# Attention slots 8 to 23: products and normalisation of an octet behind the next maximum step, first projections half an octet later

**Trace summary.** One profiled execution on the slowest core, in us unless ns is written; L12 is line 12 of the kernel. 1 busy time (PEld: TensorE's weight loads), 2 busy tenths in 40 slices (PEclk: granted clock), 3 DMA queues, 4 the chain that ended last, 5 costly groups with the idle time before them and its releaser, 6 DMA issues.

```text
span 992.6 us, 18802 instructions
## 1 busy us (share of the span) xinstructions
PE 893.8 (90%) x7940; PEld 532.4 (54%) x7941; DVE 584.1 (59%) x1216; ACT 419.2 (42%) x523; POOL 146.5 (15%) x267
## 2 busy tenths in 40 slices
PE   5689899788889899999998999999998999998976
PEld 3466455444445455655665556645654456646645
DVE  3465787756767665556687755567646565651110
ACT  1133442223443265368333675367323775381220
POOL 3211221111112112101122211001210002010010
PEclk7699999999999799999998999999999999999989
DMA  8350000000000000010010000000000000000000
GB/s 283 106 170 2 1 2 2 1 1 1 2 2 1 1 1 1 1 44 2 1 44 1 1 1 2 17 7 1 2 22 1 1 2 2 22 1 22 1 21 25
DMA packets 15388, 20.35 MB, mean 21 GB/s; under 512 B 856, under 2 KB 13378, under 8 KB 15298
## 3 DMA queue, kind: packets, MB, share of 16 engines
q1 hardware_dynamic: 15055, 19.01, 5.8%
q10 hardware_dynamic: 243, 0.07, 0.0%
HBM read 14.88 MB, written 4.19 MB: 19 GB/s over the span
## 4 chain that ended last, share of the span: by engine, by line
PE 73%; DVE 13%; ACT 7%; issue 2%; POOL 0%; DVEq 0%; ACTq 0%
PE ps L1802 11%; PE ps L1781 10%; PE ps L1112 8%; PE ps L1055 8%; PE ps L1203 8%; PE ps L1339 8%; PE ps L1147 7%; DVE neg_max L1070 5%; ACT arena L1128 4%; PE ps L1050 3%; PE ps L1308 2%; PE ps L1116 2%; PE ps L1106 2%; DVE tile_max L1250 1%; DVE arena L1277 1%
## 5 line engine op out<-in xcount | busy, mean ns | idle before, releaser
L1070 DVE TENSOR_REDUCE neg_max<-ps 128x16 f32<-128x1232 f32 (+1 forms) x96 | 165.3, 1722 | 98.1 <-PE ps L1055 97.5
L1128 ACT ACTIVATE arena<-ps 77x1024 f32<-77x1024 f32 (+1 forms) x128 | 123.8, 1018 | 186.4 <-PE ps L1116 186.2
L1157 DVE STREAM_TRANSPOSE arena<-ps 128x512 f32<-128x512 f32 x96 | 68.4, 712 | 108.4 <-PE ps L1147 108.2
L1781 PE MATMUL ps<-arena,w 128*128 128x512 f32 x256 | 122.9, 612 | 7.8 <-ACT arena L1319 7.5
L1802 PE MATMUL ps<-w_gated,arena 128*128 128x256 f32 x512 | 115.7, 382 | 5.0 <-ACT arena L1787 5.0
L1802 PEld LDWEIGHTS ps<-w_gated,arena 128*128 128x128 f32 x512 | 95.7, 190 | 25.1 <-issue 11.2
L1128 ACT ACTIVATE arena<-ps,key_bias 77x1024 f32<-77x1024 f32 x64 | 67.6, 1105 | 83.3 <-PE ps L1116 83.2
L1112 PE MATMUL ps<-arena,k_ctx_all 32*77 32x256 f32 x1024 | 81.0, 402 | 13.1 <-DVE neg_max L1070 12.2
L1319 ACT ACTIVATE arena<-ps,affine 128x512 f32<-128x512 f32 x64 | 46.3, 774 | 102.4 <-PE ps L1308 93.2
L1781 PEld LDWEIGHTS ps<-arena,w 128*128 128x128 f32 x256 | 45.9, 193 | 56.2 <-issue 48.7
L1810 DVE TENSOR_TENSOR arena<-arena,ps 128x256 f32<-128x256 f32 x32 | 13.5, 422 | 103.6 <-PE ps L1802 100.7
(11 more groups left out here) (158 smaller groups left out, 1256.5 us busy)
## 6 DMA issues: line engine op xcount, KB each, us to landing
out<-arena SPq DMA_DIRECT2D x8, 512.0 KB, 2.9
arena<-in_x SPq DMA_DIRECT2D x4, 512.0 KB, 4.2
arena<-in_x SPq DMA_DIRECT2D x2, 1024.0 KB, 7.0
w<-in_mlp_W SPq DMA_DIRECT2D x2, 1024.0 KB, 10.7
w_gated<-in_adaLN_W SPq DMA_DIRECT2D x1, 1536.0 KB, 12.4
arena<-in_mask SPq DMA_DIRECT2D x1, 1024.0 KB, 11.8
arena<-in_adaLN_W SPq DMA_DIRECT2D x1, 768.0 KB, 13.2
w_qkv<-in_qkv_W SPq DMA_DIRECT2D x1, 768.0 KB, 8.2
```

The source lines that it names most:

```text
L1070: nc.vector.tensor_reduce(peaks[:, self.n % 2, h, :, :, 2 * m:2 * m + 2], ps[:, 0:GROUPS, 0:4 * self.keys].rearrange("p i (t s k) -> p i t ...
L1128: nc.scalar.activation(weights_e[0:self.keys, o % 2, 2 * pair:2 * pair + 2] .rearrange("p i s q -> p (i s q)"), ps[0:self.keys, 2 * pair:2 ...
L1157: nc.vector.transpose(out_t[:, o % 2], ps[:, 4, :]).then_inc(out_read.sem, 1)
L1781: last = nc.tensor.matmul(bank_of(self.unit), w_1[:, c, self.f * P:(self.f + 1) * P], xT_mlp[:, c, :], start=(c == 0), stop=(c == C - 1))
```

**Old kernel.**

- time, median of 3 runs (lowest to highest): 1000.52 us (994.96 to 1003.22)
- time of the profiled execution: 994.8 us
- its span: 992.6 us
- mean granted TensorE clock: 0.962
- TensorE matmuls busy: 893.8 us (90%)
- VectorE busy: 584.1 us (59%)
- ScalarE busy: 419.2 us (42%)
- GpSimd busy: 146.5 us (15%)

**Computes.**

```python
# layer 0
xq, xkv = _ada_ln(x_q, t_vec, Wss_q, bss_q), _ada_ln(x_kv, t_vec, Wss_kv, bss_kv)
scores = jnp.einsum('bqhd,bkhd->bhqk', q, k) / jnp.sqrt(jnp.float32(dh))
attn = jax.nn.softmax(scores, axis=-1)
out = jnp.einsum('bhqk,bkhd->bqhd', attn, v).reshape(B, Lq, H)
x = x_q + (out @ Wp + bp)
# layer 1
x = x + g_msa * self_out                      # masked self attention, rotary q and k
xc = _ln(x, normc_w) * (1 + sc_x) + sh_x
cross = _attn(qc, kc, vc, cond_kv_mask[:, None, None, :]).reshape(b, s, d) @ co_W
x = x + g_x * cross
xm = _ln(x, norm2_w) * (1 + sc_mlp) + sh_mlp
h = jax.nn.gelu(xm @ mlp_W1 + mlp_b1, approximate=True)
return x + g_mlp * (h @ mlp_W2 + mlp_b2)
```

**Modification.**

`FIRST_MLP` was the slot behind the first one of layer 1, which is 8; it becomes N, which is 24. It is read in three places. In slots 8 to 23 TensorE now issues the products of the octet before behind `max_scores` and no longer ahead of it and of the even place; VectorE normalises that octet behind the maximum's reduction and no longer ahead of it; and the first output projection of the slot stands in place 6 and no longer in place 5, so that the MLP pieces are dealt out anew around it. Slots 0 to 7 had this order already, and no work is added or taken away.

```diff
-        FIRST_MLP = slot_of[0, 0, 1] + 1
+        FIRST_MLP = N
```

**Effect.** Slower: a run takes 3.2% more time than it did.

The changed kernel takes 1029.22 us (median; 1026.11 to 1030.46), and the kernel before beside it 998.81 us: 1.0318 times the time, 95% interval 1.0281 to 1.0354. It is slower by some 30 us. 1010 us were forecast, with a range up to 1024 us; the direction was right, the size was not.

A forecast was written before the change was run, and what follows sets the result against it. TensorE, its matmuls busy 90% of the span, was taken to bound the kernel, with only its waits changing. +23 us under the exponential, -9.5 for the maximum and -3.5 from other waits gave +10 us: 1010 us, range 997 to 1024 us.

The forecast's parts named there:

- What bounds, and which side pays: Whole kernel: TensorE bounds it, its work unchanged; only waits move, the exponential's half of an octet losing, the maximum's gaining.
- The waits under the exponential: First half of each octet: 46 of 61 octets with a maximum step lose 0.5 us each, +23 us.
- the one octet behind the 0.5 us: Octet with exponential from 643.89 to 645.82: 0.43 us to the next weights load; without products, about 0.64 us of wait.
- The 2.9 us that the forecast gave as waits for the exponential before: TensorE's waits for the exponential before the change, 2.9 us: hidden now, and would not stay so.
- The gain under the reduction: Second half of each octet: products there and later normalisation remove nearly all 9.5 us of waits for the maximum.
- The 3.5 us from other waits: Other TensorE waits, such as a projection's for its normalisation or pieces whose input is then ready: 3.5 us come back.
- the forecast of +10 us: Whole kernel: the sum +23 - 9.5 - 3.5 = +10 us, for a predicted time of 1010 us.
- the range that was stated: Time of the changed kernel: 997 to 1024 us around the predicted 1010 us.

**Why the prediction was right in direction and too small.**

**The main cause of the loss.** In the kernel before, 1.07 us of products in each octet kept TensorE at work while ScalarE took the exponential that TensorE needs next. The change took them out of there, and TensorE waits: for the exponential 28.0 us and no longer 6.3, from the first octet of slot 8 to the end. Behind some of these waits its clock falls to half, which costs again. With the products alone put back ahead of the maximum step, and the rest of the change kept, the kernel took 1000.77 us, 1.0044 times the kernel before, where the whole change gave 1.0318. With the exponential cut by about 0.85 us in each octet of slots 8 to 23, half of it left out, the two orders took 988.08 us (the changed one) and 991.58 us: the loss needs an exponential that is longer than what is left to do under it.

**What bounds, and which side pays: right.** The forecast said that TensorE's work stays the same, that its waits move, and that the half of an octet under the exponential loses more than the other half gains. In one octet, with the same pieces in either kernel, TensorE waited 1.97 us in the changed kernel and 0.97 us with the products put back ahead.

**The waits under the exponential: 23 us were forecast and 26 us came, in part by luck.** The forecast took 46 of the 61 octets that still have a maximum step, at 0.5 us each. TensorE's idle time between the matmuls ahead of that step and the step's first matmul, with an overlap counted as negative, adds up over these octets to 1.1 us before and 27.0 us after. The exponential ends it in 49 of them, and did so in 11. But the one octet behind the 0.5 us was read wrongly. Its slack was taken from the end of the exponential to the next step's first weight load, 0.43 us, and that load runs under the MLP piece ahead of it. The piece's matmuls end at 644.90 + 1.94 = 646.84, which is 1.02 us behind the exponential. Taking 1.07 us of products away bares some 0.05 us there, and not 0.64. The changed kernel did wait 0.77 us in that octet, but because the exponential began 0.78 us behind the scores; the forecast had it begin right behind them. Twelve such octets, with a delay of 0.3 to 1.7 us, make 13.1 of the 25.9 us; the other 49 make 12.8. The 2.9 us that the forecast gave as waits for the exponential before were one of two rows; with the other, 1.1 us, they are 4.0 us from 380 us on.

**The gain under the reduction: 9.5 us were forecast, 9.1 us came.** From the first octet of slot 8 on the waits for the maximum fell from 12.0 to 2.9 us; the forecast had counted from 380 us only. The products under the reduction brought this, and hardly VectorE's later normalisation: with the products put back ahead and the normalisation left behind, these waits were 11.1 us.

**The 3.5 us from other waits: they didn't come.** The forecast gave no row for them. All other waits of TensorE's matmuls, from the first octet of slot 8 on, were 22.3 us before and 24.2 us after. Projections waited 3.9 us for their normalisation before and 2.1 after, but a wait for gated weights grew from 1.1 to 3.0 us.

**The step that failed: the forecast counted waits at their own length, and had no term for the clock.** From the last octet of slot 8 to the last of slot 23 TensorE was granted half its clock (1.2 GHz) for 6.8 us before and for 30.7 us after. Ahead of each of the six falls of the changed kernel stands a single wait, of 1.79, 1.94, 1.97, 3.02, 2.04 and 2.04 us, and five of the six are waits for an exponential. With matmuls of no use put into the waits for the exponential, the half clock there went down to 3.4 us and the kernel to 1.0215 times the kernel before: 27.3 us less at half clock gave back 11.8 us, 0.43 us for each. The Trainium skill, "TensorE: Matmul & The Clock Gate", section "Terms", puts the cost at the throttled time times one half; by that, as an estimate, the 27.3 us would be 13.7 us. The run shows 11.8, a little less, and in some of the throttled parts matmuls don't fill the whole time (5.75 of 6.83 us in one). A second price comes from slots 0 to 7, where both kernels issue the same matmuls: 37.5 us at half clock and not 13.7 took 8.5 us longer, 0.36 us for each.

How much half clock the change adds is better taken from all executions than from two traces, since it differs between executions even where the matmuls are the same. By their mean granted clock it is 111 us an execution in the changed kernel and 77 us in the kernel before. These 34 us are worth some 12 to 15 us, an estimate from the two prices.

**The sum.** Under the exponential +25.9, maximum -9.1, other waits +1.9: +18.7 us of waits, read from one trace of each kernel. With 12 to 15 us for the clock that is 31 to 34 us, where the medians are 30.4 us apart (28 to 35 by the interval). Without the clock the forecast of +10 us would still have been some 9 us low, 5.4 of them by the other waits; that alone would have left the time at about 1019 us, inside the range that was stated. The clock took it out of there.

**What to carry to other kernels.**

When work is moved from one wait of an engine to another, set the wait that it uncovers against the work that remains there octet by octet, and start from when the awaited instruction really begins, not from when it could. Count the work up to where its last matmul ends, not to where the next weights load, which can be under that matmul. A wait of TensorE can cost more than its length: look for what the granted clock does right behind it, and price that from the trace's own stretches at half clock. If nothing useful is left for such a wait, even useless matmuls can pay, here 11.8 us of a stretch of 578.

**What the runs showed that was not expected.**

The clock fell behind single waits of about 2 us in a kernel whose TensorE is busy nine tenths of the time, and in the stretch from slot 8 to slot 23 it stayed at half for 3.4 or 6.8 us each time. It isn't so behind each such wait: in the kernel before one of 2.06 us, at 892.56 us, has no fall behind it. One of 2.50 us for a maximum, at 519.78 us of the kernel before, has a fall behind it; the same wait, 2.51 us at 520.64 us, has none in the order before with half of the exponential left out. In slots 0 to 7, where all six traces have the same matmuls in the same order, the time at half clock lies between 13.7 and 37.5 us, and the slots take between 249.5 and 258.0 us. What decides this was not found.

A good part of the waits is not the exponential's own length. In the changed kernel 13.1 of the 25.9 us by which TensorE's idle time ahead of the maximum step grew stand in the twelve octets where the exponential began 0.3 to 1.7 us behind the scores. In ten of them ScalarE had a Gelu to finish ahead of it, in two some other work, and in all of them a table to load. Each load is 1.28 us, and each batch of Gelus needs two, one to Gelu and one back to the exponential. The kernel before has such a delay too, of 0.4 to 1.0 us in eleven octets, but only 0.9 us of idle time in them: its products covered the rest. The Trainium skill, "ScalarE: Activation LUTs", section "What ACT_TABLE_LOAD costs", gives about 1283 ns for one, and the rows of both kernels have 1283 ns. What a plan with fewer such changes would bring was not tried.
